# A perceiver layer with a mixture of experts: context load apart from its last rows, and a new step order of the last groups

### What does this kernel compute?

```python
x = x + cross_attention(layernorm(x), ctx)      # x (64, 32, 256), ctx (64, 257, 256), one head
x = x + self_attention(layernorm(x))            # 16 heads of 16, rotary factors, causal
x3 = layernorm(x) + x                           # as rows of 2048 tokens
gates = softmax(layernorm(x) @ gate_W)          # 8 experts, the 2 largest, scaled to a sum of 1
out = x3 + sum_k gate_k * (relu(xn @ W1[e_k] + b1[e_k]) @ W2[e_k] + b2[e_k])
```

### What was edited?

The context's last rows get a semaphore and a step of their own. SyncE issues them, and the expert weights, behind the store of a slot; the first turn waits for the context alone, and the mix for the last rows. At the start the last rows of groups 0 and 1 are loaded behind the context of group 1.

```diff
             def load_context(g):
                 sp.dma_start(ctx_in[:, g.p]...).then_inc(ctx_loaded[g.p], 16)
-                sp.dma_start(ctx_last[:, g.p],
-                             src[:, S - 1:S].broadcast_to([GB, T, D])).then_inc(ctx_loaded[g.p], 16)
+
+            def load_last_rows(g):
+                src = ctx[bass.ds(g.index() * GB, GB)]
+                sp.dma_start(ctx_last[:, g.p], src[:, S - 1:S].broadcast_to([GB, T, D])).then_inc(last_loaded[g.p], 16)
...
             def slot(a, b, d, c, f):
-                if a is not None and not (isinstance(a.i, int) and a.index() + 2 >= G):
+                following = a is not None and not (isinstance(a.i, int) and a.index() + 2 >= G)
+                if following:
                     load(Group(a.i, a.c + 2))
-                run((load_expert, a), (store, d))
+                run((store, d))
+                if following:
+                    load_last_rows(Group(a.i, a.c + 2))
+                run((load_expert, a))
...
             def cross_mix(a):
+                dve.wait_ge(last_loaded[a.p], a.visits() * 16)
                 dve.wait_ge(s["mix_ps"], a.count())
...
                 if b == 0:
-                    pe.wait_ge(ctx_loaded[g.p], g.visits() * 32)
+                    pe.wait_ge(ctx_loaded[g.p], g.visits() * 16)
```

```diff
# GpSimd
-            run((residual2, group(14)), (residual3, group(12)), (gather, early(0)), (gather, early(1)), (gather, early(2)),
-                (gather, early(3)), (rstd3, group(13)), (rstd2, group(15)), (scatter, group(12)), (residual2, group(15)),
+            run((gather, early(0)), (gather, early(1)), (gather, early(2)), (rstd2, group(15)), (rstd3, group(13)), (residual3, group(12)),
+                (gather, early(3)), (gather, early(4)), (residual2, group(14)), (gather, early(5)), (rstd3, group(14)), (gather, early(6)),
...
# VectorE
-            run((cross_largest, group(15)), (self_sums, group(13)), (cross_bias, group(15)), (self_scaled, group(13)),
...
-                (norm3, group(13)), (weights_sum, group(12)), (first_table, group(15)), (mean3, group(13)), (chosen_rows, group(12)),
...
-                (keys_second, group(15)), (queries_of, group(15)), (gate_sum_of, group(13)), (gates_of, group(13)), (self_largest, group(15)),
-                (largest_gates, group(13)), (less_largest, group(15)), (hidden, early(0)), (self_end, group(14)),
+            run((first_table, group(15)), (logits_largest, group(12)), (cross_largest, group(15)), (cross_bias, group(15)),
...
+                (mean3, group(13)), (gate_places, group(12)), (normed3, group(13)), (hidden, early(0)), (keys_first, group(15)),
+                (logits_largest, group(13)), (keys_second, group(15)), (self_sums, group(14)), (gate_sum_of, group(13)),
...
# TensorE
-                (self_out, group(13)), (self_values, group(14)), (cross_out, group(15)), (turn_rows, early(0)), (turn_rows, early(1)),
-                (ranks, group(12)), (self_weightsT, group(14)), (norm3T, group(13)), (self_mix, group(14)), (up_first, early(0)),
-                (up_rest, early(0)), (norm2T, group(15)), (logits_rows, group(13)), (self_keys, group(15)), (self_queries, group(15)),
+                (self_out, group(13)), (cross_out, group(15)), (self_values, group(14)), (turn_rows, early(0)), (self_weightsT, group(14)),
+                (ranks, group(12)), (up_first, early(0)), (turn_rows, early(1)), (up_rest, early(0)), (norm2T, group(15)),
+                (up_first, early(1)), (turn_rows, early(2)), (up_rest, early(1)), (norm3T, group(13)), (self_keys, group(15)),
...
# ScalarE
-                (self_exp, group(14)), (values, group(14)), (current_w1, early(0)), (expert_xT, early(0)), (current_w1, early(1)),
+                (current_w1, early(0)), (current_w1, early(1)), (self_exp, group(14)), (expert_xT, early(0)), (expert_xT, early(1)),
```

More of the change, by code:

```diff
@@ L360, in perceiver_layer @@
         ctx_loaded = [sem("ctx_loaded0"), sem("ctx_loaded1")]
+        last_loaded = [sem("last_loaded0"), sem("last_loaded1")]
         out_stored = sem("out_stored")
-        ones_set, power_set, fused, fused_copied, fused_bias, bias_copied = (
-            sem(n) for n in ("ones_set", "power_set", "fused", "fused_copied", "fused_bias", "bias_copied"))
-        names = ("stats1 mv1 eps1 rstd1 xn1 xn1T_ps xn1T_ready x_bv_ready qbk0 qbk_ready qkT_ps qkT_ready "
+        ones_set, constants_set, fused, fused_copied, fused_bias, bias_copied = (
+            sem(n) for n in ("ones_set", "constants_set", "fused", "fused_copied", "fused_bias", "bias_copied"))
+        names = ("stats1 mv1 eps1 rstd1 xn1 xn1T_ps xn1T_ready x_bv_ready qbk0 qkT_ps qkT_ready "
                  "turned ctxT_ready scores smax_ready ebias_ready probs_ready recip1 probsT_ps probsT_ready "
@@ L376, in perceiver_layer @@
         rows_stored = [sem("rows_stored0"), sem("rows_stored1")]
-        slots_empty, spare_set, spare_stored, gate_in, w1_in, w2_in, exp_b_in, tri_ready = (
-            sem(n) for n in ("slots_empty", "spare_set", "spare_stored", "gate_in", "w1_in", "w2_in", "exp_b_in", "tri_ready"))
+        slots_empty, spare_stored, gate_in, w1_in, w2_in, exp_b_in, tri_ready = (
+            sem(n) for n in ("slots_empty", "spare_stored", "gate_in", "w1_in", "w2_in", "exp_b_in", "tri_ready"))
         scattered = [sem("scattered0"), sem("scattered1")]
@@ L434, in _ @@
             load(Group(0, 1))
+            for c in range(2):
+                load_last_rows(Group(0, c))
             with nc.allow_non_contiguous_dma(reason="bias columns"):
@@ L437, in _ @@
                     sp.dma_start(b1_cols[:, :, m], b1[:, m * P:(m + 1) * P].rearrange("e p -> p e")).then_inc(exp_b_in, 16)
-            sp.wait_ge(spare_set, 1)
+            sp.wait_ge(constants_set, 2)
             sp.dma_start(normed_rows[N:N + P], exp_scaled[:, 0]).then_inc(spare_stored, 16)
@@ L499, in _ @@
             nc.gpsimd.memset(eps[:], LN_EPS)
-            nc.gpsimd.memset(power[:], -0.5).then_inc(power_set, 1)
-            pool.wait_ge(power_set, 1)
-            nc.gpsimd.memset(exp_scaled[:, 0], 0.0).then_inc(spare_set, 1)
+            nc.gpsimd.memset(power[:], -0.5).then_inc(constants_set, 1)
+            pool.wait_ge(constants_set, 1)
+            nc.gpsimd.memset(exp_scaled[:, 0], 0.0).then_inc(constants_set, 1)
             nc.gpsimd.memset(routed_before[:], 0.0)
@@ L594, in scatter_out @@
                     in_=exp_scaled[:, t.pair], in_offset=None).then_inc(scattered_out[t.pair], 16)
-            run((residual2, group(14)), (residual3, group(12)), (gather, early(0)), (gather, early(1)), (gather, early(2)),
-                (gather, early(3)), (rstd3, group(13)), (rstd2, group(15)), (scatter, group(12)), (residual2, group(15)),
[L598 to L604, removed]
+            run((gather, early(0)), (gather, early(1)), (gather, early(2)), (rstd2, group(15)), (rstd3, group(13)), (residual3, group(12)),
+                (gather, early(3)), (gather, early(4)), (residual2, group(14)), (gather, early(5)), (rstd3, group(14)), (gather, early(6)),
+                (scatter_out, early(0)), (residual2, group(15)), (gather, early(7)), (scatter, group(12)), (scatter_out, early(1)),
+                (gather, early(8)), (residual3, group(13)), (gather, early(9)), (gather, early(10)), (scatter_out, early(2)),
+                (rstd3, group(15)), (scatter, group(13)), (scatter_out, early(3)), (gather, early(11)), (scatter, group(14)),
+                (scatter, group(15)), (scatter_out, early(4)), (gather, early(12)), (gather, early(13)), (scatter_out, early(5)),
+                (scatter_out, early(6)), (scatter_out, early(7)), (scatter_out, early(8)), (scatter_out, early(9)), (residual3, group(14)),
+                (scatter_out, early(10)), (scatter_out, early(11)), (gather, early(14)), (residual3, group(15)), (gather, early(15)))
             def step(t, following, after, ahead):
@@ L743, in expert_xT @@
                 nc.scalar.copy(xgT[:, t.pair], turn_bank(t)[:, 0:D].rearrange("p (c t) -> p c t", c=DC)).then_inc(s["xgT_ready"], 1)
-            run((norm1T, group(15)), (self_weightsT, group(13)), (norm3T, group(12)), (queries, group(15)), (norm2T, group(14)),
-                (cross_exp, group(15)), (gates_exp, group(12)), (cross_probsT, group(15)), (self_yT, group(13)), (cross_mixT, group(15)),
-                (self_exp, group(14)), (values, group(14)), (current_w1, early(0)), (expert_xT, early(0)), (current_w1, early(1)),
[L748 to L757, removed]
@@ new lines, in _ @@
+            run((norm3T, group(12)), (self_weightsT, group(13)), (norm1T, group(15)), (queries, group(15)), (norm2T, group(14)),
+                (gates_exp, group(12)), (cross_exp, group(15)), (cross_probsT, group(15)), (self_yT, group(13)), (cross_mixT, group(15)),
+                (current_w1, early(0)), (current_w1, early(1)), (self_exp, group(14)), (expert_xT, early(0)), (expert_xT, early(1)),
```

(81 more changed lines are left out.)

18 lines of the change are left out of this document (removed).

### What did one profiled run look like?

One profiled execution on the slowest core, in us unless ns is written; L12 is line 12 of the kernel. 1 busy time (PEld: TensorE's weight loads), 2 busy tenths in 40 slices (PEclk: granted clock), 3 DMA queues, 4 the chain that ended last, 5 costly groups with the idle time before them and its releaser, 6 DMA issues.

```text
span 475.0 us, 13385 instructions
## 1 busy us (share of the span) xinstructions
PE 399.6 (84%) x4785; PEld 331.9 (70%) x4785; DVE 246.1 (52%) x922; ACT 216.6 (46%) x488; POOL 180.9 (38%) x266
## 2 busy tenths in 40 slices
PE   7577799989998899999999297777989999999900
PEld 6444577767776777777777186666979999999800
DVE  2023366757766676776777344453434334334336
ACT  1232465555545555466554315342545555555300
POOL 1011133444344434444343342444444455554310
PEclk9578899999999999999999679997999999999965
DMA  8932553356424653355512110212222222222169
GB/s 230 231 86 83 168 157 119 81 161 178 121 87 141 166 168 107 84 160 166 184 40 70 45 24 13 57 22 69 68 61 68 75 68 68 79 69 79 34 217 335
DMA packets 49356, 52.75 MB, mean 111 GB/s; under 512 B 16784, under 2 KB 36432, under 8 KB 49296
## 3 DMA queue, kind: packets, MB, share of 16 engines
q1 hardware_dynamic: 42368, 39.78, 29.3%
q0 software_dynamic: 4768, 10.28, 7.1%
q10 hardware_dynamic: 2176, 2.10, 1.4%
HBM read 42.65 MB, written 9.76 MB: 110 GB/s over the span
## 4 chain that ended last, share of the span: by engine, by line
PE 45%; DMA 25%; DVE 12%; SPq 6%; issue 5%; POOL 3%; ACT 1%; ACTq 1%; DVEq 1%; POOLq 0%
DMA ctx_last<-in_ctx 22%; PE xa L1366 13%; PE gp L1417 5%; PE sa L1417 5%; DVE k_heads L893 4%; PE xa L1260 4%; PE sa L1187 4%; PE turn L1393 4%; PE turn L1157 4%; DMA w<-choice_rows 2%; SPq L405 2%; PE sa L1134 2%; DVE qT L884 2%; PE turn L1134 1%; SPq L401 1%
## 5 line engine op out<-in xcount | busy, mean ns | idle before, releaser
L1366 PEld LDWEIGHTS xa<-ctxT,ctx_in 128*128 128x128 f32 x624 | 78.0, 197 | 3.0 <-issue 1.0
L1366 PE MATMUL xa<-ctxT,ctx_in 128*128 128x128 f32 x624 | 78.8, 281 | 0.6 <-ACT ctxT L743 0.6
L592 POOL DMA_INDIRECT choice_rows<-exp_scaled,ids x39 | 38.2, 979 | 61.7 <-DVE exp_scaled L1083 60.9
L1157 PE MATMUL turn<-cst,ctx_in 128*128 128x128 f32 x256 | 42.4, 295 | 19.6 <-DMA ctx_last<-in_ctx 18.8
L630 ACT COPY ctxT<-turn 128x512 f32<-128x512 f32 x64 | 37.2, 589 | 40.0 <-PE turn L1157 40.0
L1157 PEld LDWEIGHTS turn<-cst,ctx_in 128*128 128x128 f32 x256 | 32.1, 151 | 24.8 <-DMA ctx_last<-in_ctx 13.6
L512 POOL TENSOR_TENSOR var_eps<-mean_var,eps 128x1 f32<-128x1 f32 x48 | 9.9, 206 | 101.1 <-DVE mean_var L778 99.4
L581 POOL DMA_INDIRECT ctxT<-normed_rows,ids x39 | 37.7, 967 | 22.2 <-issue 11.4
L1068 DVE TENSOR_TENSOR ctxT<-xa,b_cols 128x512 f32<-128x512 f32 x39 | 27.0, 691 | 35.7 <-PE xa L1366 31.9
L737 ACT COPY ctx_in<-w 128x1024 f32 x39 | 40.8, 1045 | 8.4 <-issue 6.5
L552 POOL DMA_INDIRECT slots<-slot_row,place_slot x32 | 32.3, 1010 | 23.3 <-DVE place_slot L877 13.8
(11 more groups left out here) (165 smaller groups left out, 835.6 us busy)
## 6 DMA issues: line engine op xcount, KB each, us to landing
ctx_in<-in_ctx SPq DMA_DIRECT2D x16, 1024.0 KB
w<-in_W SPq DMA_DIRECT2D x16, 512.0 KB, 7.1
x_in<-in_x SPq DMA_DIRECT2D x16, 128.0 KB, 2.2
ctx_last<-in_ctx SPq DMA_DIRECT2D x16, 128.0 KB
normed_rows<-xn SPq DMA_DIRECT2D x16, 128.0 KB, 4.5
w<-choice_rows ACTq DMA_DIRECT2D x8, 256.0 KB, 7.7
w<-choice_rows SPq DMA_DIRECT2D x8, 256.0 KB, 7.2
out<-x SPq DMA_DIRECT2D x8, 256.0 KB, 6.2
```

The source lines that it names most:

```text
L592: nc.gpsimd.indirect_dma_start(out=choice_rows, out_offset=bass.IndirectOffsetOnAxis(ap=ids[:, t.slot, 2:3], axis=0), in_=exp_scaled[:, t. ...
L1157: last = nc.tensor.transpose(turn[(b + 1) // 2 % 2][:, (c * SK + k) * P:(c * SK + k + 1) * P], ctx_in[:, g.p, b, k, c * P:(c + 1) * P], ident)
L1366: last = mm(xa[t.pair][:, m * P:(m + 1) * P], w1_now[:, t.pair, k, m * P:(m + 1) * P], xgT[:, t.pair, k], start=(k == 0), stop=(k == DC - 1))
```

### What were the times without the change?

| | |
|---|---|
| median of 3 runs | 479.34 us (475.49 to 479.42) |
| profiled execution | 476.85 us, span 475.0 us |
| mean granted clock of TensorE | 0.933 |
| busy: PE, PEld, DVE, ACT, POOL | 84%, 70%, 52%, 46%, 38% |

### Did it help?

Faster: a run takes 6.6% less time than it did.

The changed kernel takes 446.12 us (median, 445.38 to 447.46) against 477.62 us (475.49 to 479.42) before on the same chip: ratio 0.9345, 95% interval 0.9289 to 0.9402, 31.5 us less. Both are medians of four executions. One execution of the kernel before, beside the last experiment, took 1329 us and is left out of its time and ratio. The busy shares show that no work went: TensorE was busy for 399.6 us and is for 390.3 us, VectorE for 246.1 and 247.5 us. What went is idle time, and time at the low clock.

What follows compares the result with a forecast made beforehand. It took the loop as bound through ctx_last with TensorE nearly full, then a chain of table, ids, gathers and rstd. Sum: 479.3 - 6 (loop) - 9 (260 to 350 us) = 464 us, between 454 and 474 us.

Steps and rivals of the forecast that it cites:

- the loop hangs on this transfer: Group loop to about 250 us: the link through ctx_last takes 6.7 us of a turn of 14.2 us.
- I count 6 us: Group loop: gain from taking the last rows and their issue out of the link, at most 10 us over 14 groups.
- priced at 0.7 us by their bytes: Group loop: last rows, 128 KB behind 1,024 KB, cost some 0.7 us of 7 us by share of bytes.
- a cap of 1.1 us of wait: Group loop: TensorE has only 1.1 us of wait to give a group, from 10.7 + 4.9 = 15.6 us.
- Nothing for the later expert loads: Group loop: issuing the expert loads later was counted as no gain.
- the 7 us of above among them: Stretch from 260 to 350 us: 9 us won of TensorE's 22 us idle, these 7 us included.
- The path was read rightly: Behind 258 us: chain of first tile table on VectorE, ids, four gathers on GpSimd, then rstd of the last groups.
- The ids were guessed 6 us earlier: Behind 258 us: ids held by the last scatter and the expert loads, near 257 us, 6 us earlier.
- Three gathers in place of four: Behind 258 us: three gathers ahead of the rstd instead of four, worth 1.4 us.
- TensorE's 22 us of idle time: From 260 to 350 us: TensorE idle for 15.9 + 6.1 = 22 us, of which 9 us won.
- The feared outcome: Tile steps ahead of group 15's keys make in-order engines wait on a late gather: 486 us; slower by over 1%: 0.05.
- From tile 12 on nothing changed: From 350 us on: TensorE is full and nothing changes.

Runs made afterwards that it cites:

- the last experiment: Kernel with the new context load, old lists and first table at the head, with the second tile table also moved back: 458.34 us, ratio 0.9502.

### Why the prediction missed: both terms of the sum were too small

The forecast was 464 us (454 to 474), from 6 us in the loop of the groups and 9 us in the written-out stretch. Measured were 446.1 us, a gain of 31.5 us in place of 15.

**The main cause of the outcome: the first turn of a slot no longer waits for the last rows of the context.** That the loop hangs on this transfer was right. With the new context load alone, and the old lists of steps, the kernel took 460.8 us against 476.75, 16.0 us less (ratio 0.9635), more than half of the whole gain. With only the wait taken apart and all transfers issued in the old order it took 463.9 us, 12.9 us less. In the kernel before the turns that waited for the last rows began 7.5 us (median; 7.2 to 9.4) behind the context's issue; the context alone lands 6.0 us behind it in the changed kernel and 6.3 us with the old lists. The Trainium skill, in "DMA: Bandwidth & Descriptors", section "Queues, rings and completion order", says that on each transfer engine descriptors are consumed in ring order, though a later one may finish its write before an earlier one. The trace agrees with the order: the last rows, issued behind the context in one queue, came in behind it.

**The step that failed in the loop: "I count 6 us".** The new context load alone gave 16.0 us. The count had three faults.

- The last rows' share of the link was priced at 0.7 us by their bytes, with a cap of 1.1 us of wait that TensorE had to give per group. The link in fact became 1.2 to 1.5 us shorter, by the landings above. The cap came from adding the waits of the matmuls (10.7 us) and of the weight loads (4.9 us), which begin at the same instants and are the same waits counted twice: it was 10.7 / 14 = 0.76 us. Both are below what was measured, 0.92 us a group (15.06 to 14.14 us from group 3 to 14). In this stretch all idle time of TensorE went, also the part put down to other releasers, as one would expect of a loop that hangs on one transfer: 11.3 us of idle before, 1.5 after, beside 154.4 and 154.0 us of work. Its total idle time was the size to take; the 6 us counted had no row of their own.
- The first 40 us were left out, as the rows of the wait began at 40 us. From 0 to 40 us TensorE's matmuls waited 8.1 us for the same transfers, nearly as long as in the 220 us behind; after the change 3.1 us. From the scores of group 0 to those of group 3 the kernel before took 46.4 us, with the new load alone 42.3 us, with the whole change 41.2 us.
- The clock was not priced, though here it is the small part. TensorE stood at times at the low one of its two levels (1.2 GHz, against 2.4) in these groups: the scores of groups 1 and 2 took 1.94 and 1.95 us before, 1.08 and 1.08 us after, and the granted clock from 56 to 72 us was 0.89 before and is 1.00. The Trainium skill, in "TensorE: Matmul & The Clock Gate", "Part 1: The HAM clock gate", describes the gate as opened by activity; the trace agrees, as the clock rises where the waits go. But with the new load this start took 42.3 and 42.4 us in the two executions whose clock from 24 to 38 us was 0.59 and 0.56, and 40.9 to 41.3 us in three where it was 0.81 to 0.97. By these figures the clock is worth some 1 to 2 us here, as an estimate, and the wait most of the 5.

"Nothing for the later expert loads" was wrong by a little: with the expert weights behind the store as the only change the kernel was 1.05% faster (ratio 0.9895, 0.9845 to 0.9945). Once the wait is split, what this still adds is not clear of the noise.

**The step that failed in the written-out stretch: 9 us, "the 7 us of above among them".** The path was read rightly: table, ids, gathers, rstd. The two sizes worked out for it came true as well. The ids were guessed 6 us earlier, held by the last scatter; against the scores of group 14 they came 5.6 us earlier (25.7 us behind them before, 20.1 us after), and the last scatter held them. Three gathers in place of four ahead of the rstd were worth 1.4 us by the count; the rstd came 4.6 us behind the landing of the ids in place of 5.9. What failed is the total that TensorE's 22 us of idle time would give back: from the scores of group 14 to the first down projection of tile 12 it took 116.7 us before and 104.0 us after, 12.7 us less, and TensorE's granted clock there went from 0.91 to 1.00. So 9 us was too little by some 4.

The lists as a whole were worth 11.1 us (ratio 0.9727) with the old context load, and 2.9% (0.9635 to 0.9345, about 14 us) with the new one. Moving the table to the head of the old lists gave 1.0%, about 5 us, with intervals that just meet; moving it back in the new lists cost 2.1%, about 9.4 us. Turned round, the other moves of the lists are worth about 4.5 us with a late table (0.9635 to 0.9542, with overlapping intervals) and 9 us with an early one (0.9535 to 0.9345). The totals do not show that the early table is worth more in the new lists; the traces of the stretch alone say so: it went from 115.6 to 113.5 us with the old lists, and from 110.6 to 104.0 us with the new ones, where four traces of one and the same order there differ by 2.4 us.

The likely reason, argued from the traces, is that the early table feeds the tiles earlier and only the new orders give TensorE something to do meanwhile. In the 20 us from the scores of group 15 on TensorE was busy for 14.4 us with the early table and the old order, and for 17.8 us with both; the granted clock was 0.91 in the one and 1.00 in the other. Which of the other moves does most stays open. The second table was a candidate, with a wait of 5.15 us behind it; with it moved two steps further back in the old order that wait went, shorter ones of 1.58 and 2.31 us came up, and the time (ratio 0.9502 against 0.9535) shows no clear difference.

**What held.** From tile 12 on nothing changed: 120.6 us before and 121.2 us after to the end. The feared outcome, that tile steps ahead of the keys of group 15 make the engines hold each other up, did not come: TensorE was busy for 17.8 of its first 20 us there.

**The range.** It was built around a sum of 15 us, 10 us to either side, well under what the rows offered. The trace before had 8.1 + 10.7 us of wait on the transfer, and 22 us of idle time in the written-out stretch, some 41 us in all without what the low clock costs; the change took 31.5 of them.

### What carries over to other kernels?

A transfer that closes the loop is worth up to the whole idle time of the busiest engine in it; size it by that idle time, over all of the run and the start above all, not by the bytes taken out or by the wait under one name, and never add the waits of matmuls and weight loads. Where engines work through lists in order, moving one producer forward pays in full only when the consumers' lists have work to put in the gap: here the same step took 2.1 us off its stretch in the old lists and some 6.5 us in the new ones, in one trace each. And an idle stretch of TensorE can also slow what follows it, so read the granted clock of the stretch beside its idle time.

### What did the runs show of the hardware?

- Moving a later transfer in one queue changed the loop: with 512 KB of expert weights moved from right behind the last rows to behind a store some 4 us later, a group took 14.60 instead of 15.06 us, and the kernel 1.05% less. The weights themselves landed 7.1 us behind their issue before, and 4.0 us in that kernel. The store, now ahead of them, landed 2.4 us behind its issue in place of 4.5. Which of these landings shortens the group is not shown. And the context alone, with the weights right behind it, landed as fast as without (6.3 us median in both kernels).
- The start varies between executions. The scores of group 0 began at 24.04 us with the new load and the old lists and at 21.58 us in the changed kernel, which is the same program up to there; the three other kernels with that load began them at 24.10, 24.34 and 25.50 us, those with the old load at 25.56, 25.81 and 25.91 us. So some 2.5 to 4 of the 17.9 us by which the two profiled executions differ at group 15 may be chance.
- The low clock came with the waits of about 7 us: the stretch of 10 us that holds one had a granted clock of 0.66, both in the kernel before (261 to 271 us, wait of 7.32 us) and in the new lists with the late table (250 to 260 us, wait of 6.98 us). With waits of 1.4 us, four of them in the kernel after from 302 to 314 us, it stayed at 1.00.
